# Token rows by indexed gathers and scatters: one load and eight stores become 32 gathers and 32 scatters

## The chip, the cores and the metric

The kernel runs on one core of a Trainium2 chip. The metric is device time in microseconds (us) of one execution. The kernel before took a median of 873.02 us over three runs (870.42 to 873.5). The profile below comes from one further execution, whose span, from the first to the last instruction, is 868.3 us.

Engines are named as in the profile: PE is TensorE, DVE is VectorE, ACT is ScalarE, POOL is GpSimd, SP is SyncE. A DMA moves data between the chip's main memory (HBM) and the on-chip memory (SBUF); 16 DMA engines serve the core.

## The reference, cut to what matters

The input is x of shape (16, 64, 16, 16): 16 images, 64 channels, 256 positions. Six layers follow one another, each added to its input:

```python
x = x + linear_attention(group_norm(x))      # L0: conv block with memory keys, two RMS norms
x = gamma * attention(x) + x                 # L1
t = to_tokens(x)                             # 16 images x 256 tokens x 64 channels
t = t + multi_query_attention(layer_norm(t)) # L2, 8 heads
t = t + mixture_of_experts(layer_norm(t))    # f2: 8 experts, top 2, hidden 256, exact gelu
t = t + attention(layer_norm(t))             # L3
t = t + mixture_of_experts(layer_norm(t))    # f3
return from_tokens(t)
```

All of it is float32. There are 4096 tokens of 64 floats, so one token's row is 256 bytes and the whole is 1 MB.

## The kernel before, in words

The residual stream lives in one SBUF tile, `T` (128 partitions x 32 token tiles x 64 channels). Partition p of token tile n holds one token. Every layer reads `T` and adds its result to it in place. The two HBM tensors that face it, `x_tok` (what `T` starts with) and `out` (what it ends as), have the same layout, partition first: the 32 rows of one partition lie one behind the other, 8 KB in all.

The program is a chain of blocks, one for each phase. In a block each engine has its own list of instructions and they meet through semaphores. A block begins and ends at a barrier: every engine first lets its own instructions drain, signals, and goes on only when all have signalled. So the slowest engine of a block sets when the next one begins.

The phases that matter here:

- **Load and group norm** (the first block of `phase_load_and_norm0`, lines 221 to 350). SP issues all loads on its one hardware queue, in this order: the image `xf` in two halves (L226), constants `con` (L227), small parameters `par` (L228), the first layer's weights (L230), `vm` (L231), `T` (L232), the remaining weights in two halves (L234). DVE waits for `xf` and takes the group norm's statistics (L291); PE waits for five of the loads, up to `vm`, and sums the statistics over channel pairs (L242, L244); DVE scales the weights (L315 to L322) and normalizes `xf` (L334, sixteen instructions); ACT squares (L272), PE sums (L252), DVE inverts (L343) and scales again (L348). ACT at last rounds the remaining weights (L280). POOL has nothing in this block.
- **L0** (the second block, lines 379 to 566). POOL starts with the low part of the rounded weights (L546, one long instruction), then waits for `T`, and for each image adds the layer's result to two token tiles of `T` (L555 to L566). PE, ACT and DVE do the attention.
- **L1, L2, f2, L3** read and write `T` in SBUF alone.
- **f3** (`phase_ffn` with an output). Eight chunks of four token tiles (512 tokens). PE runs two matmuls into and two out of the hidden layer for each of 16 blocks; ACT applies the gelu (L1248); DVE weighs the experts and, when a chunk is done, adds it to `T` (L1358). POOL has two small jobs for each chunk: a power for the gate weights (`gap`, L1395) and the layer norm's application (`norm`, L596 to L602). SP waits for each chunk of `T` and stores it with one DMA of 128 partitions x 1 KB (L1414), and at the end waits until all eight have landed.

The order of each engine's work is written out by hand; no planner stands behind it. SP's queue holds nothing but the loads and the eight stores.

Of the kernel before, what the change touches and what calls it, by code (L numbers as in the profile page):

```python
# [22 lines left out]
ds = bass.ds  # L23

P = 128
B, C, N = 16, 64, 256
TB = N // P
NT = B * TB
# [9 lines left out]
TC = 4  # L38
NC = NT // TC
# [46 lines left out]
def live(b, n):  # L86

    return not isinstance(b, int) or 0 <= b < n
# [26 lines left out]
def build(nc, x_feat, x_tok, weights, small, consts, vmem, out):  # L115
    ctx = ExitStack()
    with ctx:
        def sb(name, shape, dt=F32):
            return ctx.enter_context(nc.sbuf_tensor(name, shape, dt))
# [14 lines left out]
        neg_half = sb("neg_half", [P, TC])  # L134
        euler = sb("euler", [P, TC])
        zero1 = sb("zero1", [P, 1])

        def W(name, a=0, b=None):
            lo, hi = SECTIONS[name]
# [5 lines left out]
        def cst(name):  # L145
# [19 lines left out]

        phase_load_and_norm0(nc, Scope(nc), psum, T, w_raw, w_hl, par, con, sel, vm, neg_half, euler, zero1,
                             prm, cst, x_feat, x_tok, weights, small, consts, vmem,
                             x_in, w0_in, w_in, t_in, ctx, xh, xl, W)
        shared = (st6, mv, ve, rstd, xc, xd, xh, xl)
        counts = phase_small_attention(nc, Scope(nc), sem, "l1", psum, T, shared, W, ident, neg_half, False,  # L170
                              zero1[:, 0:1], zero1[:, 0:1], None, prm("gamma"), float(L1_D) ** -0.5)
# [3 lines left out]
                           out_done)  # L175
        phase_small_attention(nc, Scope(nc), sem, "l3", psum, T, shared, W, ident, neg_half, True,
                              prm("bq"), prm("bk"), prm("bv"), None, float(D3) ** -0.5, counts)
        phase_ffn(nc, sem, "f3", psum, T, shared, W, prm, ident, cst, sel, neg_half, euler, ffn_buffers, out, out_done, counts2)


def phase_load_and_norm0(nc, sb, psum, T, w_raw, w_hl, par, con, sel, vm, neg_half, euler, zero1,
                         prm, cst, x_feat, x_tok, weights, small, consts, vmem,
                         x_in, w0_in, w_in, t_in, ctx, xh, xl, W):

    bank = [psum[:, i, :] for i in range(8)]
    ident = cst("ident")
# [2 lines left out]
    def sem(name):  # L189
        sems.append(nc.alloc_semaphore(name=name))  # L190
        return sems[-1]
# [25 lines left out]
    nrm_max, nrm_rec, xn_done = sem("nrm_max"), sem("nrm_rec"), sem("xn_done")  # L217
    spread = sem("spread")
    w_hi = sem("w_hi")
    PAIRS = B // 2  # L220

    with nc.Block() as block:
        @block.sync
        def _(sp):
            for half in range(2):
                sp.dma_start(xf[half * C:(half + 1) * C, :, :], x_feat).then_inc(x_in, 16)  # L226
            sp.dma_start(con[:, :], consts).then_inc(w0_in, 16)  # L227
            sp.dma_start(par[:, :], small).then_inc(w0_in, 16)  # L228
            for half in range(2):
                sp.dma_start(w_raw[half * C:(half + 1) * C, 0:L0_COLS], weights[:, 0:L0_COLS]).then_inc(w0_in, 16)  # L230
            sp.dma_start(vm[:, :], vmem).then_inc(w0_in, 16)  # L231
            sp.dma_start(T[:, :, :], x_tok).then_inc(t_in, 16)  # L232
            for half in range(2):
                sp.dma_start(w_raw[half * C:(half + 1) * C, L0_COLS:WCOLS],  # L234
                             weights[:, L0_COLS:WCOLS]).then_inc(w_in, 16)

        @block.tensor
        def _(pe):
# [142 lines left out]
    with nc.Block() as block:  # L381
# [160 lines left out]
        @block.gpsimd  # L542
        def _(pool):

            pool.wait_ge(w_hi, 1)
            nc.gpsimd.tensor_tensor(w_hl[C:P, L0_COLS:WCOLS], w_raw[C:P, L0_COLS:WCOLS],  # L546
                                    w_hl[C:P, L0_COLS:WCOLS].bitcast(F32), ALU.subtract).then_inc(w_hi, 1)
            pool.wait_ge(w_hi, 2)
            pool.wait_ge(t_in, 16)

            def step(s, p):

                if live(s - 2, B):
                    pool.wait_ge(s_["omax"], s - 1)
                    nc.gpsimd.tensor_tensor(orn[p][:, :], oss[p][:, :], neg_half[:, 0:TB], ALU.pow).then_inc(s_["orn"], 1)  # L555
                    nc.gpsimd.tensor_tensor(og[p][:, :, :], oo[p][:, :, :],
                                            g2x8[:, :].unsqueeze(1).to_broadcast([P, TB, C]), ALU.mult)\
                        .then_inc(s_["ogain"], 1)
                    pool.wait_ge(s_["orn"], s - 1)
                    pool.wait_ge(s_["ogain"], s - 1)  # L560
                    nc.gpsimd.tensor_tensor(on[p][:, :, :], og[p][:, :, :],
                                            orn[p][:, :].unsqueeze(2).to_broadcast([P, TB, C]), ALU.mult)\
                        .then_inc(s_["onorm"], 1)
                    pool.wait_ge(s_["onorm"], s - 1)
                    tb = T[:, ds(2 * s - 4, TB), :]
                    nc.gpsimd.tensor_tensor(tb, tb, on[p][:, :, :], ALU.add).then_inc(s_["t1"], 1)  # L566
            steps(pool, 3, B - 1, B + 2, step)
# [533 lines left out]
    }  # L1101


def phase_ffn(nc, sem, tag, psum, T, shared, W, prm, ident, cst, sel, neg_half, euler, buf, out, out_done, counts=None):


    bank = [psum[:, i, :] for i in range(8)]
# [28 lines left out]
    with nc.Block() as block:  # L1136
# [248 lines left out]
        def _(pool):  # L1385
# [11 lines left out]
            def step(c, p):  # L1397
                if live(c + 1, NC):
                    gap(c + 1)
                if live(c + 2, NC):  # L1400
                    norm(c + 2, p)

            norm(0, 0)
            norm(1, 1)
            gap(0)
            steps(pool, 2, NC - 2, NC, step)

        if out is not None:
            @block.sync
            def _(sp):  # L1410

                with sp.Fori(0, NC) as c:
                    wait(sp, "t", c + 1)
                    sp.dma_start(out[:, ds(c * TC, TC), :], T[:, ds(c * TC, TC), :]).then_inc(out_done, 16)  # L1414
                sp.wait_ge(out_done, 16 * NC)
    return s_


# [92 lines left out]
```

## Time and profile before

| what | value |
|---|---|
| time, median of 3 runs | 873.02 us (870.42 to 873.5) |
| span of the profiled execution | 868.3 us |
| PE busy | 740.8 us, 85% |
| DVE busy | 571.4 us, 66% |
| ACT busy | 530.7 us, 61% |
| POOL busy | 218.4 us, 25% |
| DMA moved | 9.85 MB: 8.29 read, 1.05 written, the rest instructions |

The span runs from the first instruction to the last; 873.02 less 868.3 leaves 4.7 us of the median around it. Busy shares are means over the whole span, in which one phase after another has its own limit. DMA engines are busy in the first two of 40 slices (0 to 43 us) and hardly at all afterwards. DMA-issuing instructions are not counted as busy on their engine.

### The profile page before, as it was taken

The page shows a single profiled execution, that of the slowest core. Times are in us where ns is not written, and L with a number is a line of the kernel's source. Part 1 is how long each engine was busy: PE and PEld are TensorE (multiplying, and loading weights), DVE is VectorE, ACT ScalarE, POOL GpSimd, SP SyncE. Part 2 cuts the span into 40 slices and gives each one's busy share as a digit, 9 for nine tenths or more (in the row PEclk, how much of TensorE's full clock was granted, in tenths as well). Part 3 has the DMA queues.
Part 4 walks back from the last instruction along what each step waited for, and adds up shares of the span by engine and source line. Part 5 has one row for each costly group of instructions (what it writes and reads, how often), then busy time and mean ns, then how long its engine had stood idle before and what let it go on. Part 6 is the DMA issues. An engine that isn't in the chain of part 4 may idle for free. (4 is left out here: it accounts for less than half of the span.)

```text
span 868.3 us, 14874 instructions
## 1 busy us (share of the span) xinstructions
PE 740.8 (85%) x4244; PEld 494.9 (57%) x4244; DVE 571.4 (66%) x1752; ACT 530.7 (61%) x1360; POOL 218.4 (25%) x405
## 2 busy tenths in 40 slices
PE   0628986896899999999669999999589589999997
PEld 0316875795767777777445454554389444555453
DVE  3589893685899999999535555552588545555542
ACT  0415552673788888888546666666177356666664
POOL 0052444100343443443221112110432212211100
PEclk9968685897999999999969999999689789999999
DMA  9500000000000000000000000000000000000000
GB/s 265 117 0 1 0 0 2 1 0 2 1 2 1 0 0 0 0 0 1 2 0 1 2 1 1 0 1 0 1 2 0 1 1 7 7 8 6 6 7 12
DMA packets 2115, 9.85 MB, mean 11 GB/s; under 512 B 276, under 2 KB 1432, under 8 KB 1560
## 3 DMA queue, kind: packets, MB, share of 16 engines
q1 hardware_dynamic: 2072, 9.34, 4.2%
q8 instruction: 20, 0.33, 0.2%
q14 instruction: 23, 0.19, 0.1%
HBM read 8.29 MB, written 1.05 MB: 11 GB/s over the span
## 5 line engine op out<-in xcount | busy, mean ns | idle before, releaser
L1248 ACT ACTIVATE ff_h<-psum,par 128x512 f32<-128x512 f32 x256 | 174.5, 688 | 106.5 <-PE psum L1172 104.8
L1182 PE MATMUL psum<-ff_h,par 128*64 128x512 f32 x512 | 138.7, 620 | 0.1
L962 ACT ACTIVATE l_pr<-psum,l_nm 128x256 f32<-128x256 f32 x256 | 118.5, 484 | 4.1 <-DVE l_nm L998 4.0
L1171 PE MATMUL psum<-xh,w_hl 128*128 128x512 f32 x256 | 115.7, 452 | 0.0
L1172 PE MATMUL psum<-xl,w_hl 128*128 128x512 f32 x256 | 102.8, 401 | 0.0
L1342 DVE TENSOR_TENSOR ff_part<-psum,ff_yb 128x512 f32<-128x512 f32 x48 | 33.2, 692 | 94.2 <-ACT ff_yb L1239 94.1
L596 POOL TENSOR_TENSOR rstd<-ve,neg_half 128x4 f32<-128x4 f32 (+1 forms) x40 | 35.5, 888 | 219.8 <-DVE ve L591 219.8
L1171 PEld LDWEIGHTS psum<-xh,w_hl 128*128 128x128 f32 x256 | 49.3, 193 | 71.8 <-ACT ff_h L1248 66.5
L995 DVE TENSOR_REDUCE l_sm<-psum 128x4 f32<-128x1024 f32 x64 | 78.2, 1222 | 3.4 <-PE psum L871 1.7
L883 PE MATMUL psum<-l_pr,l_wz 128*64 128x256 f32 x512 | 69.3, 391 | 1.3 <-POOL l_wz L1062 1.3
L870 PE MATMUL psum<-l_kh,l_qh 128*128 128x256 f32 x256 | 67.7, 296 | 0.8 <-ACT l_pr L962 0.8
L1062 POOL TENSOR_TENSOR l_wz<-par,l_rz 128x128 f32<-128x128 f32 x128 | 48.6, 402 | 73.8 <-DVE l_rz L991 73.3
L871 PE MATMUL psum<-l_kl,l_qh 128*128 128x256 f32 x256 | 64.6, 284 | 0.0
L1395 POOL TENSOR_TENSOR ff_ex<-euler,ff_dm 128x4 f32<-128x4 f32 x16 | 16.1, 1007 | 190.7 <-DVE ff_dm L1274 190.7
L962 ACT ACTIVATION_READ_ACCUMULATOR l_pr<-psum,l_nm 128x1 f32 x256 | 54.8, 214 | 0.0
L1172 PEld LDWEIGHTS psum<-xl,w_hl 128*128 128x128 f32 x256 | 49.5, 193 | 5.8
L943 ACT CAST l_qh<-psum 128x512 fp32r<-128x512 f32 x64 | 37.7, 589 | 23.4 <-PE psum L860 23.4
L1182 PEld LDWEIGHTS psum<-ff_h,par 128*64 128x64 f32 x512 | 25.5, 136 | 44.5 <-issue 39.1
L985 DVE TENSOR_TENSOR l_qh<-psum,l_qh 64x512 fp32r<-64x512 f32 x64 | 44.5, 695 | 9.6 <-ACT l_qh L943 7.5
L870 PEld LDWEIGHTS psum<-l_kh,l_qh 128*128 128x128 f32 x256 | 49.4, 193 | 1.7 <-issue 1.6
L859 PE MATMUL psum<-xh,w_hl 128*128 128x256 f32 x128 | 40.1, 335 | 11.7 <-DVE l_qh L985 10.7
L871 PEld LDWEIGHTS psum<-l_kl,l_qh 128*128 128x128 f32 x256 | 49.6, 194 | 0.0
(208 smaller groups left out, 1664.9 us busy)
## 6 DMA issues: line engine op xcount, KB each, us to landing
w_raw<-weights SPq DMA_DIRECT2D x2, 1508.0 KB, 26.6
xf<-x_feat SPq DMA_DIRECT2D x2, 1024.0 KB, 9.7
par<-small SPq DMA_DIRECT2D x1, 1312.0 KB
T<-x_tok SPq DMA_DIRECT2D x1, 1024.0 KB, 16.2
out<-T SPq DMA_DIRECT2D x8, 128.0 KB, 1.8
con<-consts SPq DMA_DIRECT2D x1, 499.5 KB
w_raw<-weights SPq DMA_DIRECT2D x2, 96.0 KB
vm<-vmem SPq DMA_DIRECT2D x1, 2.0 KB
```

Of the source, the lines that this page charges most:

```text
L859: nc.tensor.matmul(o, w, xh[bp][:, 0:N], start=True, stop=False)
L870: nc.tensor.matmul(unit(c % 2, u), w, kh[bp][:, :], start=True, stop=False)
L871: last = nc.tensor.matmul(unit(c % 2, u), w, kl[bp][:, :], start=False, stop=True)
L883: last = nc.tensor.matmul(G[i][par * C:(par + 1) * C, :], wz[c][:, par, a, :], pr[c][:, par * TB + a, :], start=(half == 0 and a == 0), st ...
L962: last = nc.scalar.activation(pr[c][:, u, :], unit(c % 2, u), ACT.Exp, bias=nm[c][:, u:u + 1], scale=SCALE, accum_out=z[c][:, u:u + 1])
L985: nc.vector.tensor_tensor(qh[c % 2][C:P, :], Q[C:P, :], qh[c % 2][C:P, :].bitcast(F32), ALU.subtract).then_inc(cs["qlo"][c], 1)
L995: nc.vector.tensor_reduce(sm[c][:, :], S_ALL[c % 2], AX, ALU.max).then_inc(cs["max"][c], 1)
L1062: last = nc.gpsimd.tensor_tensor(wz[c][:, par, :, :], wo4[:, :, c % 2, :], rz[c][:, par * TB:(par + 1) * TB].unsqueeze(2).to_broadcast([P, ...
L1171: nc.tensor.matmul(HP[i % 2], w, xh[p][:, :], start=True, stop=False)
L1172: nc.tensor.matmul(HP[i % 2], w, xl[p][:, :], start=False, stop=True).then_inc(s_["h"], 1)
L1182: nc.tensor.matmul(Y[g % 2][u * C:(u + 1) * C, :], w2[:, b * C:(b + 1) * C], f["h"][(2 * m + u) % 4][:, :], start=(m % HB == 0), stop=(m % ...
L1248: nc.scalar.activation(f["h"][j % 4][:, :], HP[j % 2], ACT.Gelu, bias=b1[:, block_of(j):block_of(j) + 1]).then_inc(s_["gelu"], 1)
```

## The change

The one load of `T` and the eight stores of `out` are replaced. A small tile `rows` is filled by POOL with p x 32 + n in partition p, column n: the number of the row of `x_tok` (seen as 4096 rows of 256 bytes) that belongs there. In the load block POOL then issues 32 gathers, one for each token tile, each of which fetches the 128 rows that column n names. In f3, POOL issues four scatters for each chunk, each of which writes 128 rows of one token tile to the rows that the column names. SP no longer loads `T` and stores nothing. POOL's wait for `T` in L0 becomes a wait for all 32 gathers, and the last wait for the stores moves from SP to POOL. POOL's steps in f3, a loop before, are written out.

```diff
+        rows = sb("rows", [P, NT], mybir.dt.uint32)
...
             sp.dma_start(vm[:, :], vmem).then_inc(w0_in, 16)
-            sp.dma_start(T[:, :, :], x_tok).then_inc(t_in, 16)
             for half in range(2):
...
+        @block.gpsimd
+        def _(pool):
+            nc.gpsimd.iota(rows[:, :], [[1, NT]], base=0, channel_multiplier=NT).then_inc(rows_set, 1)
+            pool.wait_ge(rows_set, 1)
+            for n in range(NT):
+                nc.gpsimd.indirect_dma_start(out=T[:, n, :], out_offset=None,
+                                             in_=x_tok.rearrange("p n c -> (p n) c"),
+                                             in_offset=bass.IndirectOffsetOnAxis(ap=rows[:, n:n + 1], axis=0))\
+                    .then_inc(t_in, 16)
...
             pool.wait_ge(w_hi, 2)
-            pool.wait_ge(t_in, 16)
+            pool.wait_ge(t_in, 16 * NT)
...
                 if live(c + 2, NC):
                     norm(c + 2, p)
+                if out is not None and live(c - 1, NC):
+                    store(c - 1)
+
+            def store(c):
+                wait(pool, "t", c + 1)
+                for j in range(TC):
+                    nc.gpsimd.indirect_dma_start(out=out.rearrange("p n c -> (p n) c"),
+                                                 out_offset=bass.IndirectOffsetOnAxis(ap=rows[:, TC * c + j:TC * c + j + 1], axis=0),
+                                                 in_=T[:, TC * c + j, :], in_offset=None).then_inc(out_done, 16)
...
-            steps(pool, 2, NC - 2, NC, step)
-
-        if out is not None:
-            @block.sync
-            def _(sp):
-
-                with sp.Fori(0, NC) as c:
-                    wait(sp, "t", c + 1)
-                    sp.dma_start(out[:, ds(c * TC, TC), :], T[:, ds(c * TC, TC), :]).then_inc(out_done, 16)
-                sp.wait_ge(out_done, 16 * NC)
+            if out is None:
+                steps(pool, 2, NC - 2, NC, step)
+            else:
+                for c in range(NC + 1):
+                    step(c, c % 2)
+                pool.wait_ge(out_done, 16 * NT)
```

POOL at the program's start, before (const-uint8-127 is a constant of the program; L546 is in the second block):

```order
L1503 MEMSET const-uint8-127 128x1
L542 UNCONDITIONAL_BRANCH
L546 ISA
L546 TENSOR_TENSOR w_hl<-w_raw,w_hl 64x6032
L555 TENSOR_TENSOR orn<-oss,neg_half 128x2
```

The same place now (L240 and L243 are in the first block, L557 is what L546 was):

```order
L1520 MEMSET const-uint8-127 128x1
L238 UNCONDITIONAL_BRANCH
L240 ISA
L240 IOTA rows 128x32
L243 DMA T<-x_tok,rows 128x64 x32
L224 UNCONDITIONAL_BRANCH
L553 UNCONDITIONAL_BRANCH
L557 TENSOR_TENSOR w_hl<-w_raw,w_hl 64x6032
L566 TENSOR_TENSOR orn<-oss,neg_half 128x2
```

Thirty-two DMA issues and the numbering of the rows now stand ahead of the barrier at the first block's end (the branch at L224), where POOL had come with nothing to do.

SP at the program's start, before:

```order
L226 DMA xf<-x_feat 64x4096 x2
L227 DMA con<-consts 128x999
L228 DMA par<-small 128x2624
L230 DMA w_raw<-weights 64x384 x2
L231 DMA vm<-vmem 4x128
L232 DMA T<-x_tok 128x2048
L234 DMA w_raw<-weights 64x6032 x2
```

And SP's whole list now:

```order
L225 UNCONDITIONAL_BRANCH
L228 DMA xf<-x_feat 64x4096 x2
L229 DMA con<-consts 128x999
L230 DMA par<-small 128x2624
L232 DMA w_raw<-weights 64x384 x2
L233 DMA vm<-vmem 4x128
L235 DMA w_raw<-weights 64x6032 x2
L224 UNCONDITIONAL_BRANCH
```

Only the load of `T`, the last but two of the loads, has left the queue at the start; what stood ahead of it stands where it stood.

POOL at the end of f3, before (L1395 is `gap`, L596 to L602 are `norm`):

```order
L1395 TENSOR_TENSOR ff_ex<-euler,ff_dm 128x4
L1118 REGISTER_ALU
L596 TENSOR_TENSOR rstd<-ve,neg_half 128x4
L597 ISA
L597 TENSOR_TENSOR xc<-T,mv 128x256
L602 TENSOR_TENSOR xd<-xc,rstd 128x4x64 x2
L95 REGISTER_ALU
L95 COMPARE_AND_BRANCH
L1395 TENSOR_TENSOR ff_ex<-euler,ff_dm 128x4
L1136 UNCONDITIONAL_BRANCH
```

The same place now (L1406 is `gap`, L607 to L613 are `norm`):

```order
L1406 TENSOR_TENSOR ff_ex<-euler,ff_dm 128x4
L607 TENSOR_TENSOR rstd<-ve,neg_half 128x4
L608 TENSOR_TENSOR xc<-T,mv 128x256
L613 TENSOR_TENSOR xd<-xc,rstd 128x4x64 x2
L1419 DMA out<-T,rows 4096x64 x4
L1406 TENSOR_TENSOR ff_ex<-euler,ff_dm 128x4
L1419 DMA out<-T,rows 4096x64 x12
L1147 UNCONDITIONAL_BRANCH
```

Four scatters stand between each chunk's `norm` and the next `gap`; the last twelve are those of three chunks, and behind the last four nothing is left but the wait for their landing.

## Rows read from the trace of the kernel before

**Rows 1.** The page's chain that ended last: shares of the span by engine.

```profile
PE 19%; DVE 1%; POOL 0%; issue 0%; ACT 0%; POOLq 0%
```

**Rows 2.** Waits, 0 to 130 us: who waited for whom, us in total, times, longest.

```profile
POOL w_hl L546 <- SPq L381: 46.9, 1, 46.9
PEld psum L242 <- DMA vm<-vmem: 19.3, 1, 19.3
DVE gst L291 <- DMA xf<-x_feat: 12.4, 1, 12.4
```

**Rows 3.** Timeline 0 to 110 us: start, duration, engine, line, operation, [idle before].

```profile
0.75 1.18 SPq L226 DMA_DIRECT2D xf<-x_feat  x2
...
4.87 0.38 SPq L232 DMA_DIRECT2D T<-x_tok  x1
5.29 1.12 SPq L234 DMA_DIRECT2D w_raw<-weights  x2
...
18.99 0.18 DVE L296 TENSOR_TENSOR gsum<-gst 128x16 f32<-128x16 f32 x1
...
21.96 0.42 DVE L315 CAST sel<-con 128x512 fp32r<-128x512 f32 x1
...
24.23 5.26 DVE L334 TENSOR_SCALAR xf<-xf,grs,gnd 128x256 f32<-128x256 f32 x16
...
35.13 0.37 ACT L276 ACTIVATE nrm<-psum 16x256 f32<-16x256 f32 x1 [1.13 <-PE psum L252]
...
35.83 5.22 ACT L280 CAST w_hl<-w_raw 128x6032 fp32r<-128x6032 f32 x1 [0.32 <-DMA w_raw<-weights]
```

**Rows 4.** Timeline around the first barrier, 47 to 48.5 us.

```profile
46.31 0.69 DVE L348 TENSOR_TENSOR xf<-xf,psum 128x512 f32 x1
...
47.40 12.88 POOL L546 TENSOR_TENSOR w_hl<-w_raw,w_hl 64x6032 fp32r<-64x6032 f32 x1 [46.94 <-SPq L381]
...
47.80 12.75 DVE L476 TENSOR_TENSOR xl<-xf,xh 128x256 fp32r<-128x256 f32 x1 [0.33 <-ACT xh L436]
```

**Rows 5.** POOL's first use of `T`'s wait, in its timeline 0 to 80 us.

```profile
73.06 0.71 POOL L555 TENSOR_TENSOR orn<-oss,neg_half 128x2 f32<-128x2 f32 x1 [12.79 <-DVE oss L539]
```

**Rows 6.** DMA issues of the page: count, KB each, median us from issue to landing.

```profile
w_raw<-weights SPq DMA_DIRECT2D x2, 1508.0 KB, 26.6
T<-x_tok SPq DMA_DIRECT2D x1, 1024.0 KB, 16.2
```

**Rows 7.** DMA queue in 850 to 868.4 us (two stores): packets, MB, share of 16 engines.

```profile
q1 hardware_dynamic: 288, 0.26, 4.2%
```

**Rows 8.** The line of the stores, L1414: duration ns min/median/max; landing us.

```profile
L1414 SPq DMA_DIRECT2D out<-T x8: 338/339/365, 726.8 to 866.0; - x8
...
DMA to landing us min/median/max: 1.8/1.8/2.4
```

**Rows 9.** POOL's timeline in f3, 800 to 868 us.

```profile
813.89 1.01 POOL L1395 TENSOR_TENSOR ff_ex<-euler,ff_dm 128x4 f32<-128x4 f32 x1 [12.76 <-DVE ff_dm L1274]
...
820.56 1.19 POOL L602 TENSOR_TENSOR xd<-xc,rstd 128x256 f32<-128x256 f32 x2
834.51 1.01 POOL L1395 TENSOR_TENSOR ff_ex<-euler,ff_dm 128x4 f32<-128x4 f32 x1 [12.76 <-DVE ff_dm L1274]
```

**Rows 10.** Timeline of the end, 840 to 870 us.

```profile
849.52 0.42 DVE L1358 TENSOR_TENSOR T<-psum,T 128x256 f32<-128x256 f32 x1 [2.17 <-PE psum L1190]
...
865.41 0.42 DVE L1358 TENSOR_TENSOR T<-psum,T 128x256 f32<-128x256 f32 x1 [1.20 <-PE psum L1190]
```

**Rows 11.** Stretches: us, busy us of PE, PEld, DVE, ACT, POOL, clock, DMA share, GB/s.

```profile
15.00:20.00 5.00, 0.58 (x2) 0.50 (x2) 4.20 (x15) 0.00 (x0) 0.00 (x0) 1.00 0.98 372
35.00:40.00 5.00, 2.45 (x11) 1.85 (x11) 3.03 (x4) 4.54 (x2) 0.00 (x0) 1.00 0.00 0
```

More of the change, by code:

```diff
@@ L167, in build @@
                              prm, cst, x_feat, x_tok, weights, small, consts, vmem,
-                             x_in, w0_in, w_in, t_in, ctx, xh, xl, W)
+                             x_in, w0_in, w_in, t_in, ctx, xh, xl, W, rows)
         shared = (st6, mv, ve, rstd, xc, xd, xh, xl)
@@ L177, in build @@
                               prm("bq"), prm("bk"), prm("bv"), None, float(D3) ** -0.5, counts)
-        phase_ffn(nc, sem, "f3", psum, T, shared, W, prm, ident, cst, sel, neg_half, euler, ffn_buffers, out, out_done, counts2)
+        phase_ffn(nc, sem, "f3", psum, T, shared, W, prm, ident, cst, sel, neg_half, euler, ffn_buffers, out, out_done, counts2, rows)
 def phase_load_and_norm0(nc, sb, psum, T, w_raw, w_hl, par, con, sel, vm, neg_half, euler, zero1,
                          prm, cst, x_feat, x_tok, weights, small, consts, vmem,
-                         x_in, w0_in, w_in, t_in, ctx, xh, xl, W):
+                         x_in, w0_in, w_in, t_in, ctx, xh, xl, W, rows):
     bank = [psum[:, i, :] for i in range(8)]
@@ L219, in phase_load_and_norm0 @@
     w_hi = sem("w_hi")
+    rows_set = sem("rows_set")
     PAIRS = B // 2
@@ L1101, in ffn_alloc, with phase_ffn @@
     }
-def phase_ffn(nc, sem, tag, psum, T, shared, W, prm, ident, cst, sel, neg_half, euler, buf, out, out_done, counts=None):
+def phase_ffn(nc, sem, tag, psum, T, shared, W, prm, ident, cst, sel, neg_half, euler, buf, out, out_done, counts=None, rows=None):
     bank = [psum[:, i, :] for i in range(8)]
```

## The prediction

> **What bounds the kernel now.** I read the chain of waits first, then the timeline at the two places where the change works: the load block (0 to 47 us) and the last chunk (849 to 868 us). The chain shows PE ahead of all others and no DMA in it [rows 1]; the middle of the kernel, which works on `T` in SBUF, is not touched. So two things count: when the first barrier opens, and what lies between the last addition to `T` and the end.
>
> The load block hangs on data first and on a chain of computation afterwards. DVE starts when `xf` has landed, having waited 12.4 us, and PE's first matmul starts at 19.3 us, when the loads up to `vm` are there [rows 2]; the statistics that it needs as well were ready at 18.99 + 0.18 = 19.17 [rows 3]. Both limits bite at the same time, so either one's delay moves the chain. From there to DVE's last scaling, which ends at 46.31 + 0.69 = 47.0 us, it is computation [rows 4]. POOL waits idle for that barrier, 46.9 us [rows 2]. DMA engines are full while the loads last (share 0.98 at 15 to 20 us) and empty from 35 us on [rows 11].
>
> At the end, the last addition to `T` is over at 865.41 + 0.42 = 865.83 us [rows 10], the store is issued at 866.0 and lands 1.8 us later [rows 8], which makes the span's 868.3.
>
> **The change part by part.** The price that decides is POOL's time for issuing one indexed DMA of 128 rows; call it d. No such instruction is in the trace. From below it is bounded by SP's issue of a hardware DMA, 0.34 us [rows 8]; from above by a DMA that must land before the next is issued, 2.4 us, the longest landing of a store [rows 8]. The row nearest in kind is a small instruction that POOL works out in software, 1.01 us [rows 9]. I take d = 1.1 and keep 0.34 and 2.4 for the range.
>
> *POOL in the load block.* It can start at about 0.75 us, as SP does [rows 3]; the numbering of the rows I put at one more small POOL instruction, so the first gather starts near 1.9 us. Thirty-two of them end at 1.9 + 32 x 1.1 = 37.1 us. The barrier opens at 47.0 or later, so all of it is hidden, with 9.9 us to spare. The cover is gone when d exceeds (47.0 - 1.9) / 32 = 1.41 us; each 0.1 us beyond costs 3.2 us. Cost: 0 at my d, up to 1.9 + 76.8 - 47.0 = 31.7 us at d = 2.4.
>
> *The gathers among the loads.* What is taken from SP's queue gives nothing back: `T` stood behind all that PE's first matmul waits for [rows 3], and the weights behind it, landing at about 5.3 + 26.6 = 31.9 us [rows 6], were wanted by ACT at 35.5 (35.13 + 0.37) [rows 3]. What is added runs beside the loads on full DMA engines. Two stores, 256 rows of 1 KB, took 4.2% of 16 engines over 18.4 us, 12.4 us of engine time, or 48 ns a row [rows 7]. A row of 256 bytes then takes between a quarter of that, 12 ns, and all of it; 128 rows on 16 engines are 8 each, so a gather takes 0.10 to 0.39 us of every engine. By 19.3 us POOL has issued (19.3 - 1.9) / 1.1 = 16 gathers: 1.6 to 6.2 us of delay if the engines serve them as they come, and about nothing if long rows of the other queue hold them back. I take 0.20 us, the middle in ratio: 16 x 0.20 = 3.2 us, on the path. A gain is excluded, since nothing ahead of that point becomes shorter. The weights' landing moves to 31.9 - 3.9 + 32 x 0.20 = 34.4 us (3.9 is `T`'s megabyte of the 8.29 that moved in 31.9 us), and ACT then wants them at 38.7: still covered.
>
> *The wait for `T`.* POOL now waits for 32 gathers ahead of its first addition. Behind this wait stand POOL's L0 steps and, through them, DVE. It is reached at 73.06 us [rows 5], 36 us after the last issue; even 10 us of backlog in the queue is covered. Cost 0.
>
> *Scatters within f3.* They stand on POOL between `norm`, which ends at 821.75, and the next `gap`, which starts at 834.51 [rows 9]: 12.8 us for 4 x 1.1 = 4.4. The cover ends at d = 3.2. The chunk before the last is ready at 849.94 [rows 10], its scatters are issued by 854.4, and POOL is free long before 865.83. Cost 0. SP loses its loop, which nothing waited for.
>
> *The end.* Four scatters follow one another after 865.83: about 0.1 + 4.4 us of issue, and then the landing of the last, for which I take 2.4 us, the longest of the stores, since there are shorter and more rows. That makes 872.7, or 4.4 us more than 868.3. With d = 0.34 and 1.8 us of landing it is 869.1, +0.8; with d = 2.4 it is 877.9, +9.6.
>
> The sum: 0 + 3.2 + 4.4 = 7.6 us on a span of 868.3 gives 875.9, and with the 4.7 us that lay around the span of the median, 873.0 + 7.6 = 880.6 us.
>
> The Trainium skill, "DMA: Bandwidth & Descriptors", Rules for kernel authors, advises against many small transfers, since below 64 KB a DMA is mostly overhead; its section Anatomy of one DMA gives about 2.0 us plus bytes / 436e3 for each. By that, paid one after another, 32 gathers of 32 KB would be an estimated 66 us, and the result that of the first rival; the store's landing of 1.8 us agrees in size, and whether such times add up no row here shows.
>
> **The rivals.**
>
> *POOL becomes the bound of the load block.* If an indexed issue costs more than 1.41 us (1.51 where the loads are late by 3.2 us too), the barrier waits for POOL. At d = 2.0 the issue ends at 65.9 us, 18.9 us after 47.0, and the end costs 0.1 + 8.0 + 2.4 - 2.5 = 8.0 us: 873.0 + 26.9 = 899.9. For it: POOL needs 1.01 us even for four columns [rows 9], and here it has 128 rows to work out. Against it: twice that would be needed.
>
> *Issues at the hardware's price: not slower.* If POOL issues in 0.5 us and the long rows of the other queue hold the gathers back, the load block keeps its time, and the end costs 0.1 + 2.0 + 1.8 - 2.5 = 1.4 us: 874.4, within what can be told from no change (0.5%, 4.4 us). The point from which it decides: load delay plus end under 4.4 us, so d under 1.1 with no delay, under 0.4 with 3.2. For it: SP's 0.34 us for the same 128 partitions [rows 8]. Against it: POOL has no row near that price.
>
> *DVE and POOL shut each other out.* Beside POOL's weight subtraction of 12.88 us, a DVE instruction of 128x256 with two inputs from SBUF took 12.75 us [rows 4]: the two can wait for each other for the whole of an instruction. If an indexed issue does the same to DVE's copies and scalings from 21.96 us on (three on the weights and constants, sixteen of L334) [rows 3], each of them can wait for one gather. Late by 3.2 us, at 25.2, some 21 gathers are out and 11 left, so 11 x 1.1 = 12.1 us. Part of it hides: L334 ends at 29.5, but PE's sums last until ACT's square root follows them at 35.13 [rows 3]; with L334 12.1 us later and about 2 us for the last square and sums the path grows by 41.6 + 2 - 35.1 = 8.5 us. 873.0 + 7.6 + 8.5 = 889.1. Against it: that pair read two inputs each, these read one.
>
> The Trainium skill, "SBUF — State Buffer", SBUF: two separate sides, says that GpSimd cannot write the descriptors of its DMAs while DVE runs a copy in a two-port mode, and that whichever comes first holds the shared ports for its whole instruction. By that rule this rival would be what happens; rows 4 agree for two-input instructions, and no row here has a DMA issue of POOL.
>
> **How the numbers follow.** Forecast (880.6): 0.42. POOL as bound: 0.25. Hardware's price: 0.20. Shut out: 0.13. The forecast's own range, with load delay 0 to 6.2 and the end at d from 0.9 to 1.4, is 877 to 885. The range over all cases goes from 875, which leaves out half of the third case, to 900, which leaves out somewhat less than half of the first rival: 875 to 900. Slower by over 0.5% (above 877.4) are the forecast but for some 0.03, the first rival and the third: 0.77. Within 0.5%: 0.03 and the hardware's price but for 0.02, so 0.21. Faster: 0.02, as nothing on the path gets shorter.
>
> **What would show it.** In the profile after: POOL's queue holds 32 gather issues, whose spacing is d; they should end near 37 us, well ahead of the barrier. DVE's first statistics and PE's first matmul should start some 3 us later than 12.4 and 19.3. L334's sixteen should still take 5.3 us; if they stretch, it is the shut-out. POOL's weight subtraction should start near 50 us, released by DVE; if right after POOL's own last gather, POOL is the bound. After the last addition to `T` the four scatters and one landing should take some 7 us. The period of a chunk in f3, 20.6 us between two `gap`s [rows 9], should not change. The forecast is wrong if d lies outside 0.9 to 1.4 us, or if `xf` lands on time.

## The result and the profile after

The changed kernel took a median of 883.29 us (883.01 to 884.32, four runs) beside 873.26 us (870.42 to 873.97, four runs) of the kernel before on the same chip: a ratio of 1.0125, 95% interval 1.0105 to 1.0145, or 10.9 us more (9.2 to 12.7). The medians lie 10.0 us apart; an excess or a gain below is taken from such a ratio unless it is said otherwise. The forecast was 880.6 us, slower by 7.6. The profiled execution took 883.51 us with a span of 881.2, against 868.3 before: 12.9 us more in this pair. Lines from L213 on have moved down by 11, so L546 of before is L557, L334 is L345, and L1358 is L1369.

The chain that ended last is PE's as in [rows 1], with the last scatters as its one new piece; of the DMA issues (KB each, median us to landing) these answer to [rows 6] and [rows 8]:

```profile
PE 19%; DVE 1%; POOL 1%; issue 0%; ACT 0%; POOLq 0%
...
w_raw<-weights SPq DMA_DIRECT2D x2, 1508.0 KB, 26.9
...
out<-T,rows POOLq DMA_INDIRECT x32, 2.2
```

The load block first. POOL's timeline (start us, duration us, engine, line, operation, [idle before]) shows the gathers and the subtraction behind the barrier:

```profile
0.84 0.15 POOL L240 IOTA rows<- 128x32 uint32 x1 [0.40 <-POOLq L1520]
1.64 1.12 POOL L243 DMA_INDIRECT T<-x_tok,rows  x1 [0.65 <-POOL rows L240]
...
24.30 1.08 POOL L243 DMA_INDIRECT T<-x_tok,rows  x1 [0.30 <-issue]
...
40.81 0.94 POOL L243 DMA_INDIRECT T<-x_tok,rows  x1 [0.30 <-issue]
51.69 12.88 POOL L557 TENSOR_TENSOR w_hl<-w_raw,w_hl 64x6032 fp32r<-64x6032 f32 x1 [9.93 <-SPq L392]
```

A gather takes 0.94 us and is followed by 0.30 us in which POOL waits for nothing that the profile shows, so d is 1.25 us. The thirty-two end at 41.75 us; the subtraction starts at 51.69 in place of 47.40 [rows 4]. The block's own line, L224, says who was last at that barrier (operation and count: duration ns min/median/max, first and last start us):

```profile
L224 POOLq DRAIN  x1: 17887/17887/17887, 26.7 to 26.7; - x1
...
L224 DVEq DRAIN  x1: 545/545/545, 50.9 to 50.9; - x1
```

A drain's start is that of its sequencer, which runs ahead of the engine; its end counts. POOL's ends at 26.7 + 17.9 = 44.6 us, DVE's at 51.4, so DVE opened the barrier. But POOL's drain ends 2.8 us after its last gather, a term that stood in no sum. Against the barrier of before (47.15 us) only 2.5 us of cover were left.

Why DVE was late: the waits (who for whom: us in total, times, longest), then the timeline of all engines.

```profile
PE psum L253 <- DMA vm<-vmem: 20.5, 1, 20.5
...
DVE gst L302 <- DMA xf<-x_feat: 12.6, 1, 12.6
```

```profile
25.68 5.26 DVE L345 TENSOR_SCALAR xf<-xf,grs,gnd 128x256 f32<-128x256 f32 x16
...
37.05 0.37 ACT L287 ACTIVATE nrm<-psum 16x256 f32<-16x256 f32 x1 [1.13 <-PE psum L263]
37.33 5.20 ACT L291 CAST w_hl<-w_raw 128x6032 fp32r<-128x6032 f32 x1
...
39.57 5.92 PE L272 MATMUL psum<-nri,con 128*128 128x256 f32 x13 [2.55 <-DVE nri L354]
```

`xf` came 0.2 us later than in [rows 2], `vm` 1.2 us later; the scaling starts 1.45 us later than in [rows 3] and takes the same 5.26 us; ACT's square root (L287) is 1.9 us later. Between that root and the barrier another 2.4 us are lost. The stretches (us, busy us of PE, PEld, DVE, ACT, POOL, granted clock, DMA share, GB/s) show where:

```profile
35.00:40.00 5.00, 2.45 (x10) 1.04 (x10) 2.02 (x2) 3.58 (x3) 3.78 (x5) 0.89 0.41 71
40.00:45.00 5.00, 5.00 (x13) 3.92 (x13) 1.38 (x2) 2.53 (x1) 1.45 (x2) 0.50 0.07 19
```

In 35 to 40 us PE is as busy as in [rows 11], but from 38.9 to 45.7 us it was granted 0.50, the lower of its two levels (1.2 GHz), where the kernel before had 1.00 until 50 us. L272's matmuls lie in that stretch and DVE waits for them. The second stretch in the kernel before, where PE got through 20 matmuls in place of 13:

```profile
40.00:45.00 5.00, 4.39 (x20) 3.14 (x19) 3.03 (x5) 1.05 (x1) 0.00 (x0) 1.00 0.00 2
```

The DMA queues in 0 to 20.5 us, up to PE's first matmul (packets, MB, share of 16 engines):

```profile
q1 hardware_dynamic: 636, 4.63, 87.3%
q0 software_dynamic: 348, 0.36, 6.8%
```

At 32 packets a gather (2048 for the kernel's 64 indexed DMAs) 348 are 10.9 gathers' worth of the fifteen issued; 6.8% of 20.5 us is 1.4 us of each engine, 0.13 us for a gather.

In f3 the scatters hide:

```profile
819.95 1.04 POOL L1406 TENSOR_TENSOR ff_ex<-euler,ff_dm 128x4 f32<-128x4 f32 x1 [7.51 <-DVE ff_dm L1285]
...
827.98 1.31 POOL L1419 DMA_INDIRECT out<-T,rows  x1 [0.17 <-issue]
...
840.59 1.04 POOL L1406 TENSOR_TENSOR ff_ex<-euler,ff_dm 128x4 f32<-128x4 f32 x1 [7.51 <-DVE ff_dm L1285]
```

The period is 20.6 us as in [rows 9], and POOL still has 7.5 us of the 12.8 idle. The end does not hide, in the timeline and in the rows of f3's block line, L1147:

```profile
871.51 0.42 DVE L1369 TENSOR_TENSOR T<-psum,T 128x256 f32<-128x256 f32 x1 [1.20 <-PE psum L1201]
872.21 0.96 POOL L1419 DMA_INDIRECT out<-T,rows  x1 [11.16 <-DVE T L1369]
...
876.00 0.96 POOL L1419 DMA_INDIRECT out<-T,rows  x1 [0.31 <-issue]
```

```profile
L1147 POOLq COMPARE_BRANCH  x1: 38/38/38, 878.2 to 878.2; - x1
L1147 POOLq DRAIN  x1: 2676/2676/2676, 878.3 to 878.3; - x1
```

From the last addition to `T` (871.93 us) to the span's end are 9.3 us, against 2.5 [rows 10]: 0.3 to the first issue, 4 x 0.96 + 3 x 0.30 = 4.7 of issue, 1.3 until the last has landed, 2.7 for POOL's drain, 0.3 for the rest. Of the 12.9 us, 6.8 are this end, and 6.1 were already lost at the last addition (871.51 for 865.41), 4.35 of them at the first barrier. The other 1.75 came behind it, 1.0 in L0 (97.7 us from barrier to barrier for 96.7) and 0.75 later; their cause is not shown.

### The profile page after: what moved, and what is told of

Same layout as the page of the kernel before. It is cut to its first block and busy times, and to the rows that moved or that the text cites. A ratio compares the mean times of both kernels' runs of the same rounds, so it can differ in the third digit from the quotient of the medians.

```text
span 881.2 us, 14872 instructions
## 1 busy us (share of the span) xinstructions
PE 745.4 (85%) x4244; PEld 498.6 (57%) x4244; DVE 572.7 (65%) x1752; ACT 530.1 (60%) x1360; POOL 280.6 (32%) x470
## 3 DMA queue, kind: packets, MB, share of 16 engines
q0 software_dynamic: 2048, 2.10, 0.9%
## 5 line engine op out<-in xcount | busy, mean ns | idle before, releaser
L607 POOL TENSOR_TENSOR rstd<-ve,neg_half 128x4 f32<-128x4 f32 (+1 forms) x40 | 35.5, 886 | 219.9 <-DVE ve L602 219.9
L1073 POOL TENSOR_TENSOR l_wz<-par,l_rz 128x128 f32<-128x128 f32 x128 | 48.5, 400 | 74.2 <-DVE l_rz L1002 73.8
L1406 POOL TENSOR_TENSOR ff_ex<-euler,ff_dm 128x4 f32<-128x4 f32 x16 | 16.3, 1017 | 164.3 <-DVE ff_dm L1285 164.3
L1193 PEld LDWEIGHTS psum<-ff_h,par 128*64 128x64 f32 x512 | 25.5, 136 | 44.5 <-issue 40.1
## 6 DMA issues: line engine op xcount, KB each, us to landing
w_raw<-weights SPq DMA_DIRECT2D x2, 1508.0 KB, 26.9
```

The costliest lines, as they stand in the source:

```text
L1073: last = nc.gpsimd.tensor_tensor(wz[c][:, par, :, :], wo4[:, :, c % 2, :], rz[c][:, par * TB:(par + 1) * TB].unsqueeze(2).to_broadcast([P, ...
L1193: nc.tensor.matmul(Y[g % 2][u * C:(u + 1) * C, :], w2[:, b * C:(b + 1) * C], f["h"][(2 * m + u) % 4][:, :], start=(m % HB == 0), stop=(m % ...
```

## The experiments

Ratios are to the kernel before in the same sitting, with 95% intervals; "the end" is always the time from the end of the last addition to `T` to the end of the span.

**The two halves apart: gathers_alone and scatters_alone.** The first keeps the gathers and lets SP store as before; the second keeps the scatters and lets SP load `T`.

```diff
+                with sp.Fori(0, NC) as c:          # gathers_alone
+                    wait(sp, "t", c + 1)
+                    sp.dma_start(out[:, ds(c * TC, TC), :], T[:, ds(c * TC, TC), :]).then_inc(out_done, 16)
...
+            sp.dma_start(T[:, :, :], x_tok).then_inc(t_in, 16)          # scatters_alone
```

> The 32 gathers as in the changed kernel, the eight stores on SP as before. Theory: the changed kernel's loss has two parts, a late load block (4.3 us at the first barrier and 6.1 us by the last addition to T) and a slow end (9.3 us after that addition against 2.4). This kernel keeps the first alone: last addition to T near 871.9 us, span near 874.4, some 6 us over the kernel before. Rival, that the scatters inside f3 cost the time between: then the last addition comes near 870 us or earlier. Rival of the forecast's sum: 3.2 us alone, span near 871.5.

> The load of T on SP as before, the 32 scatters as in the changed kernel (POOL still numbers the rows). Theory: the load block keeps its time (first barrier at 47.2 us), the last addition to T comes at 865.8, and the end takes 9.3 us: span near 875.1, 6.9 us over the kernel before. Rival: the scatters shut DVE or the layer norm out inside f3; then the last addition comes later than 866.5 us and the chunk period exceeds 20.6 us.

Gathers alone: 876.8 us, 1.0042 (1.0016 to 1.0068). Scatters alone: 879.98 us, 1.0081 (1.0055 to 1.0106). The two excesses, 3.7 and 7.1 us, add up to what the whole change costs (10.9); that the parts interact does not show, though each excess is uncertain by more than 2 us. Gathers alone cost less than the 6 us expected. The end is 9.35 us with scatters alone and 2.6 with gathers alone: all of the end is the scatters'. With gathers alone PE's first matmul starts at 20.46 us, as late as in the change, but the barrier opens at 48.65, 1.5 us late in place of 4.35, with a granted clock of 1.00 until then:

```profile
40.00:45.00 5.00, 4.55 (x21) 3.37 (x20) 2.75 (x5) 2.11 (x1) 1.76 (x2) 1.00 0.08 21
```

And the trace of scatters alone shows something that no theory of the gathers allows for. Its stretch:

```profile
35.00:40.00 5.00, 2.45 (x8) 1.59 (x7) 2.02 (x2) 4.41 (x2) 0.00 (x0) 0.77 0.00 0
```

There the clock falls in the load block with no gather in it, and the barrier opens at 48.85 us though PE's first matmul is early (19.07).

**Is the load delay the gathers' place in the queue: gathers_behind_loads.** Twenty gathers, issued only when the loads for PE's first matmul have landed; SP loads the other twelve tiles.

```diff
+            pool.wait_ge(w0_in, 80)
-            for n in range(NT):
+            for n in range(20):
```

> 20 of the 32 gathers, which POOL holds back until the first five loads have landed (19.3 us); SP loads the other 12 token tiles at the old place in its queue. Theory: the gathers' traffic is what made PE's first matmul late by 1.2 us (20.5 against 19.3); here it is on time at 19.3. The gathers end at 19.4 + 20 x 1.25 = 44.4 and the drain at 47.3, so the first barrier opens at 47.2 to 47.8. The last addition to T then comes near 866.5 and the span near 876, the end being as slow as in the changed kernel. Rival, that the loss in the load block comes from POOL and DVE shutting each other out (gathers now stand beside all of DVE's scaling): PE's first matmul is on time, but the barrier opens at 50 us or later.

879.61 us, 1.0077 (1.0048 to 1.0107), that is, 4 us below the change and no further from the kernel before than scatters alone. In its timeline:

```profile
19.06 0.58 PE L256 MATMUL psum<-gsum,con 128*128 128x16 f32 x2 [19.06 <-DVE gsum L310]
...
47.50 12.88 POOL L560 TENSOR_TENSOR w_hl<-w_raw,w_hl 64x6032 fp32r<-64x6032 f32 x1 [3.12 <-SPq L395]
```

The first matmul now waits for DVE's statistics and no longer for a load, and the barrier opens where it did before. In this execution, at a granted clock of 1.00, the twenty gathers beside DVE's scalings cost nothing: the delay that gathers bring by themselves is that of their traffic ahead of `vm`.

**Is it the bytes or the number of issues: rows_of_1kb.** Eight gathers and eight scatters, each of 128 rows of 1 KB.

```diff
-            for n in range(NT):
-                nc.gpsimd.indirect_dma_start(out=T[:, n, :], out_offset=None,
+            for n in range(NC):
+                nc.gpsimd.indirect_dma_start(out=T[:, TC * n:TC * n + TC, :].rearrange("p k c -> p (k c)"), out_offset=None,
```

> Four token tiles at a time: 8 gathers and 8 scatters of 128 rows of 1 KB, in place of 32 and 32 of 256 bytes. Theory: an issue costs by its count of rows and not by their length, so each still takes 0.94 us and starts 1.25 us after the one before; gathers end near 1.6 + 8 x 1.25 = 11.6 us. At the end one scatter stands instead of four, so 3 x 1.26 = 3.8 us go: the end takes 5.5 us. In the load block fewer, longer rows: if the engine time of short rows is what delays PE's first matmul, it comes back from 20.5 toward 19.3 us. Span 877 or less; near 872 if the load block recovers too. Rival, that an issue costs by its bytes: 32 issues' worth remains, the spacing grows toward 5 us and the end stays at 9 us.

876.78 us, 1.0031 (1.0001 to 1.0061). An issue takes the same 0.95 us and 0.30 us for four times the bytes, so POOL does not pay by the byte (whether by the issue or by its 128 rows, no run here tells); the eight are out by 11.5 us. But PE's first matmul did not come back toward 19.3 us, as the expectation hoped; it is later still, 21.57 us. The gathers' queue in 0 to 20.5 us:

```profile
q0 software_dynamic: 384, 1.05, 15.5%
```

All of `T`'s megabyte has come by then, where with short rows only 0.36 MB had: the slow issue of short rows had shielded the loads. The end has one scatter, takes 4.0 us (5.5 expected), and its drain is short:

```profile
L1147 POOLq DRAIN  x1: 716/716/716, 873.6 to 873.6; - x1
```

**What if the cover is gone: gathers_twice.** 32 more gathers into a spare tile behind the first 32; POOL waits for them too.

```diff
+            for n in range(NT):
+                nc.gpsimd.indirect_dma_start(out=spare[:, n, :], out_offset=None,
```

> The 32 gathers are issued a second time into a spare tile that nothing reads, behind the first 32. Theory: POOL's issue then ends at 1.6 + 64 x 1.25 = 81.6 us, its drain takes 2.9 us more, and the first barrier opens near 84.6 instead of 51.5: 33 us more, span near 914. That would show that POOL binds the load block from the point at which its issue and drain outlast DVE. Rival, that a barrier waits for the issue on the queue alone: the queue was past the gathers at 26.7 us in the changed kernel, so the barrier would stay at 52 to 55 us, and only POOL's weight subtraction would start late.

924.45 us in a single run. POOL's timeline, then the row of POOL's drain:

```profile
80.92 0.95 POOL L250 DMA_INDIRECT spare<-x_tok,rows  x1 [0.30 <-issue]
87.45 12.88 POOL L564 TENSOR_TENSOR w_hl<-w_raw,w_hl 64x6032 fp32r<-64x6032 f32 x1 [5.58 <-SPq L399]
```

```profile
L226 POOLq DRAIN  x1: 20255/20255/20255, 66.9 to 66.9; - x1
```

Now POOL is the bound, as the first rival had it for d above 1.41, and DVE waits 39.0 us at the barrier. The last gather ends at 81.87 us and the drain 5.3 us later, at 87.15: twice the gathers, about twice the drain. The span, 921.3 us, is 7 us above the 914 expected; 2.4 of it is the drain, longer than expected, and the rest, behind the barrier, was not followed up.

**The end: last_store_by_sp and last_wait_by_sp.** The first gives the last chunk to one store of SP; the second keeps POOL's four scatters but lets SP wait for their landing, so that POOL goes straight into its drain.

```diff
+                sp.dma_start(out[:, (NC - 1) * TC:NT, :], T[:, (NC - 1) * TC:NT, :]).then_inc(last_out, 16)          # last_store_by_sp
...
-                pool.wait_ge(out_done, 16 * NT)          # last_wait_by_sp
+            def _(sp):
+                sp.wait_ge(out_done, 16 * NT)
```

> The changed kernel, but the last chunk is stored by one DMA on SP, and SP takes the last wait. Theory: what the end costs is the four issues after the last addition and POOL's drain behind them; both go, so the end takes 2.4 us again and the span falls by 6.9 us to about 874.3. POOL's drain then begins near 861 us and is over long before the end. Rival, that scatters anywhere make the end slow (a drain that starts over at the block's end, or HBM still busy): the end stays at 5 us or more.

> The changed kernel, but SP and not POOL waits for the scatters' landing at the end, so POOL reaches its drain when its last issue is over (876.96 us) and not when it has landed (878.2). Theory A: the drain is work of POOL of about 2.7 us that begins when POOL comes to it; it then ends near 879.7 and the span falls by 1.3 us to about 879.9. Theory B: the drain waits for something that follows the landing; it then ends near 881.0 whenever it begins, and takes some 4 us instead of 2.7; span unchanged at 881.2.

Last store by SP: 876.37 us, 1.004 (1.0022 to 1.0059), the end 2.4 us: what the end had cost is back, and what is left is what gathers alone cost. Last wait by SP: 883.06 us, 1.0104 (1.0076 to 1.0132), which the times alone cannot tell from the change; in the trace the end is 7.9 us in place of 9.3. The rows of its block line:

```profile
L1147 POOLq DRAIN  x1: 7652/7652/7652, 873.1 to 873.1; - x1
...
L1147 SPq COMPARE_BRANCH  x1: 33/33/33, 879.3 to 879.3; - x1
```

The last issue ends at 878.09 us, SP sees the landing at 879.3, and POOL's drain ends at 873.1 + 7.65 = 880.75, 2.7 us after the issue. So here the drain is not a wait for the data: it ends 1.5 us after they have landed, and it takes as long behind the last issue as it took behind the landing. Moved beside the landing, it hides the landing's 1.3 us.

**What the drain counts: drain_before_last.** The drains so far: 0.72 us with 8 indexed DMAs in the block, 2.4 with 28 (last store by SP), 2.68 with 32 (with or without gathers earlier), 5.3 with 64. A line through 8 and 32 is 0.06 + 0.082 for each. Here one drain of POOL is added behind the scatters of the last chunk but one.

```diff
                 if out is not None and live(c - 1, NC):
                     store(c - 1)
+                    if c - 1 == NC - 2:
+                        nc.gpsimd.drain()
```

> The changed kernel with one drain of POOL added behind the scatters of the last chunk but one, where POOL is idle. So far POOL's drain at the end of f3 took 0.72 us where 8 scatters stood ahead of it (rows of 1 KB), 2.37 us with 28 (last store by SP) and 2.68 us with 32, the same with and without 32 gathers earlier in the kernel. Theory A, the drain pays about 0.08 us for each indexed DMA issued since the drain before it: the added drain takes some 2.4 us in POOL's idle time near 865 us, the last one some 0.4 us, the end (from the end of the last addition to T to the end of the span) shrinks from 9.3 to about 7.0 us and the time to about 881.0 us. Theory B, the price is one of the block or of the program and not of what was issued since: the last drain stays near 2.7 us, the end at 9.3 us and the time at 883.3 us. Nothing before 860 us should differ under either.

881.22 us, 1.0092 (1.0058 to 1.0127). The interval holds the change's 1.0125, so the trace decides, with the rows of the two drains:

```profile
L1416 POOLq DRAIN  x1: 7362/7362/7362, 856.5 to 856.5; - x1
...
L1147 POOLq DRAIN  x1: 381/381/381, 878.7 to 878.7; - x1
```

The added one ends at 863.9 us, 2.4 after the 28th scatter, where POOL is idle; the last one takes 0.38 us for four, and the end 7.0 us. The price is one for each indexed DMA issued since the drain before it, as theory A had it. The line is a least, however: where gathers are still landing, the drain lasts longer. With the eight long rows of rows_of_1kb in the load block, this row

```profile
L224 POOLq DRAIN  x1: 16355/16355/16355, 4.7 to 4.7; - x1
```

ends at 21.1 us, 9.5 us after the last issue (11.5) and 1 us after the last packet (20.1), where the line gives 0.7. In the same way the drain ended 6.9 us after the eighth gather of long_rows_behind_loads (last packet at 35.6 us, drain's end at 36.3), and 2.3 us after the twentieth of gathers_behind_loads (the line: 1.7). In change_with_drain_and_16 it ended 3.9 us after the 32nd (2.7), for which no cause is seen. How the drain waits for data was not followed up.

**Does a late chain lower the clock: before_dve_late.** The kernel before, with one dummy reciprocal of some 1.4 us on DVE ahead of the scaling.

```diff
+            dve.wait_ge(late_set, 1)
+            nc.vector.reciprocal(late2[:, :], late[:, :])
```

> The kernel before, no gathers or scatters; DVE does one more reciprocal of 128x200 just ahead of its normalization of xf, about 1.4 us of work whose result nothing reads. This puts the chain as late as in the changed kernel (L334's place there: 25.7 us against 24.2). Theory: the rest of the load block's loss, about 2.4 us between 39 and 46 us, where PE's granted clock was 0.50 in the changed kernel and 1.00 before, comes from the chain's lateness and not from the gathers: PE's clock falls here too, the first barrier opens near 51 instead of 47.2, and the span is 4 to 6 us longer than before. Rival: the gathers themselves lower the clock; here it stays at 1.00 until the barrier, which opens at 48.6, and the span grows by about 1.4 us.

873.57 us, 1.0000 (0.9977 to 1.0023): the theory of that expectation missed. The scaling starts at 25.45 us, nearly as late as after the change, the clock stays at 1.00 until the barrier, and the barrier opens at 47.75 us. In this execution lateness alone did not lower the clock, and the time of ten runs leaves no room for the 4 to 6 us that the theory asked for; 0.6 us at the barrier cannot be seen in it.

**DVE and POOL on the same memory: subtraction_in_16.** The pair in [rows 4] on which the third rival rested, in the kernel before: POOL's subtraction cut into 16 pieces.

```diff
-            nc.gpsimd.tensor_tensor(w_hl[C:P, L0_COLS:WCOLS], w_raw[C:P, L0_COLS:WCOLS],
-                                    w_hl[C:P, L0_COLS:WCOLS].bitcast(F32), ALU.subtract).then_inc(w_hi, 1)
+            cut = [L0_COLS + (WCOLS - L0_COLS) * i // 16 for i in range(17)]
+            for i in range(16):
+                cols = slice(cut[i], cut[i + 1])
+                nc.gpsimd.tensor_tensor(w_hl[C:P, cols], w_raw[C:P, cols],
+                                        w_hl[C:P, cols].bitcast(F32), ALU.subtract).then_inc(w_hi, 1)
+                pool.wait_ge(w_hi, 2 + i)
```

> The kernel before (no indexed DMA) with POOL's subtraction of 64x6032, 12.88 us long, cut into 16 of 64x377, one after another. Beside it DVE's xl of 128x256 took 12.75 us where the next of its kind took 0.43, and PE's first L0 matmul came at 60.6 us. Theory A, the two shut each other out by the instruction: xl takes at most one piece and itself, 0.8 + 0.4 = 1.2 us, PE's first L0 matmul comes near 49.5 us, and L0 starts some 11 us earlier, of which up to 0.8 us a step is lost as long as pieces remain (until about 62 us): gain of 6 to 11 us, time 862 to 867 us. Theory B, POOL holds DVE out over all its pieces, as they follow each other closely: xl still takes 12 us or more and the time stays at 873 us or rises by the gaps. Theory C, the wait is not the shared access but L0 is bound by POOL, which needs its pieces done and its T ahead of its own L0 steps: xl is short, but the path moves to POOL, and the gain is under 3 us.

860.72 us, 0.9879 (0.9847 to 0.9911): 10.6 us faster than the kernel before (7.8 to 13.4), 12.5 between medians. The timeline:

```profile
47.36 17.43 POOL L549 TENSOR_TENSOR w_hl<-w_raw,w_hl 64x377 fp32r<-64x377 f32 x16 [46.91 <-SPq L381]
...
47.77 0.85 DVE L476 TENSOR_TENSOR xl<-xf,xh 128x256 fp32r<-128x256 f32 x1 [0.33 <-ACT xh L436]
48.68 0.19 PEld L389 LDWEIGHTS psum<-xh,w_hl 128*128 128x128 f32 x1 [2.96 <-DVE xl L476]
...
64.87 0.71 POOL L558 TENSOR_TENSOR orn<-oss,neg_half 128x2 f32<-128x2 f32 x1
```

`xl` takes 0.85 us in place of 12.75, L0's first matmul starts at 48.7 us in place of 60.6, and POOL's first L0 step moves from 73.06 [rows 5] to 64.87. That first step now waits for POOL's own pieces (17.4 us instead of 12.9, with no idle time before `orn`); from the second on POOL waits for DVE again. Of the 11.9 us by which PE's start moved L0 as a whole keeps 96.7 - 86.0 = 10.7, from barrier to barrier. The gain is that of theory A, by the ratio and by the trace inside its range of 6 to 11 us. The Trainium skill, "SBUF — State Buffer", SBUF: two separate sides, says that the port pair that DVE and GpSimd share is an exclusive lock for a whole instruction; for two-input instructions this pair of traces agrees, 12.75 us beside one long instruction and 0.85 beside short ones.

**Two versions of the change with all this: change_with_drain_and_16 and long_rows_behind_loads.** The first is the change with the added drain and the 16 pieces. The second has 8 gathers and 8 scatters of 1 KB rows, the gathers behind the first loads, and the 16 pieces.

```diff
+            pool.wait_ge(w0_in, 80)          # long_rows_behind_loads
             for n in range(NC):
```

> The changed kernel (gathers and scatters of 256-byte rows as they are) with the drain ahead of the last chunk and POOL's subtraction in 16 pieces. Theory A, the terms add, as they lie in different stages: 873.2 + 10.9 (the change) - 2.3 (the drain) - 12.5 (the pieces) = 869.3 us, so below the kernel before. Rival, the pieces give less here, since the barrier opens later and POOL's pieces and its L0 steps meet at another place: 873 us or more. The trace is also a further one with gathers among the loads: in five so far the barrier opened at 48.6 to 51.7 us, the later the lower the granted clock was between 38 and 46 us; the rival, that the gathers delay it by themselves, wants a late barrier at full clock too.

> All tokens by indexed DMAs, but 8 gathers and 8 scatters of 1 KB rows, the gathers behind the loads that PE's first matmul waits for, and POOL's subtraction in 16 pieces. Theory A: the gathers cost nothing (8 issues from about 19.5 us on end near 29.5 us, the barrier opens near 47.3 us), the one scatter of the end costs the 1.5 us that it did with rows of 1 KB (end 4.0 in place of 2.5 us), and the pieces give 12.5: 873.2 + 1.5 - 12.5 = 862.2 us. Rival, a gather costs by its bytes and takes the same from the weights, which now land later and delay ACT: barrier at 49 us or later and 864 us or more.

The first: 869.78 us, 0.9956 (0.9924 to 0.9988), with 869.3 expected of added terms. The second: 865.4 us, 0.9908 (0.9871 to 0.9946), above the 862.2 expected, which lies within the interval. Time and barrier are those of the rival (864 and 49 us or more), but not by its cause. In its trace PE's first matmul starts at 19.11 us and ACT's cast of the weights follows its root at once (36.00 us), so neither the loads nor the weights are late; the barrier opens at 49.05 us all the same, in a block whose stretch is

```profile
35.00:40.00 5.00, 2.45 (x8) 1.60 (x6) 2.02 (x2) 4.28 (x2) 0.00 (x0) 0.79 0.01 4
```

as in scatters alone. The best kernel of the study stays the one before with 16 pieces.

## Why the forecast came out near, and where its steps failed

*d.* Taken at 1.1 us, measured 1.25 (0.94 and a gap of 0.30), inside the 0.9 to 1.4 given. The end of the gathers at 41.75 us for 37.1 follows from it. The step "all of it is hidden" held, but its cover was counted wrongly: POOL's drain of 2.8 us stands between the last gather and the barrier, so at the barrier of before the cover ends at (47.15 - 2.8 - 1.64) / 32 = 1.33 us, not at 1.41. gathers_twice shows the bound that lies behind it. The estimate of 66 us by the Trainium skill ("DMA: Bandwidth & Descriptors", Anatomy of one DMA) for transfers one after another did not come about here: only the issue, 40.1 us for 32, adds up, and the transfers overlap.

*The gathers among the loads.* That their traffic delays a load which binds was right, but the term, 16 x 0.20 = 3.2 us, was too large: 10.9 gathers at 0.13 us, 1.4 us, and PE's first matmul came 1.2 us later. The place was wrong too. The forecast let `xf` and DVE's first statistics be late by 3 us, and named `xf` on time as a sign that it is wrong; `xf` came 0.2 us later, so by its own sign this step failed, and the delay fell on `vm`, behind it. gathers_behind_loads took it away. The barrier was then late by 4.35 us instead of 3.2, of which 2.4 came behind ACT's root, in a stretch at the lower clock that no step had; at full clock, with gathers alone, it was 1.5 us late. That 3.2 us lies near what gathers alone cost in time (3.7) is therefore luck: the traffic gave less than half of it.

*The wait for `T`, the weights, the scatters within f3.* At 0, as said: weights after 26.9 us for 26.6 [rows 6], and behind a later root ACT no longer waits for them; the period of f3 is 20.6 us.

*The end.* This is the term that was mis-sized: 4.4 us forecast, 6.8 measured. Issue and landing together came to 6.3 us for the 6.9 forecast; what was missing is POOL's drain, 2.7 us. The step that fails is "and then the landing of the last": it took the landing for the last thing in the program, as it is for SP's store (SP's drain takes 7 ns), while an engine that has issued indexed DMAs pays for them once more where its block ends.

*The sum.* 7.6 us forecast, 10.9 measured by the ratio, 10.0 between medians: too little at the end by 2.7 (scatters alone cost 7.1), and in the load block by 0.5 (gathers alone cost 3.7, with an interval of 1.4 to 5.9 us). The addition to the median was loose as well: the 4.7 us "around the span" are 2.3 us in the profiled execution after (883.51 - 881.2), and 1.8 to 3.5 in every execution whose span is on record; the rest was most likely the distance of the profiled execution of before from its median.

*The rivals.* POOL as bound did not happen, with 6.9 us between its drain and the barrier as it came. Issue at the hardware's price did not: 1.25 against SP's 0.34 [rows 8]. DVE and POOL shutting each other out did not: L345's sixteen still take 5.26 us, the longest gather beside DVE's copies of weights and constants takes 1.08 us for 0.94 (1.17 in gathers_behind_loads), and the longest beside the sixteen 0.99. What [rows 4] show is real, and large, but it was already there before, in another place.

*Open.* The lower clock at 38 to 46 us. With gathers among the loads it came in four traces of eight, and DVE reached the barrier at 50.5 to 51.7 us there, against 47.8 to 49.1 in the four at full clock; without them it came in two of six (48.8 and 49.0 us, against 47.1 to 47.75). It needs no gathers, and a chain made late in before_dve_late kept full clock; whether gathers make it more likely, these counts do not tell. Beside it, stages that no kernel here touches differ from execution to execution: the one after L0 took 63.7 us in the kernel before, 63.8 after and 66.1 with gathers alone. This is why 3.7 us of gathers alone cannot be split further by one trace.

## What to carry to other kernels

Price an indexed DMA three times: where its engine issues it (1.25 us here, whatever the length of a row), where its packets stand ahead of a load that someone waits for, and where the issuing engine's block ends (0.08 us for each issued since the last drain, and more while gathers are still landing). Fewer and longer rows, issued behind the loads that bind, took most of this away: by the ratios of long_rows_behind_loads and subtraction_in_16, 2.5 us were left of 10.9, with some 4 us of uncertainty. A drain put into idle time took 2.3 us off the end. And when a profile shows an instruction thirty times its usual length beside a long one of another engine, try cutting the long one: here that was worth about as much as the whole change cost (10.6 us beside 10.9).

## What the runs showed of the hardware that was not expected

- POOL's drain: 0.38 us with 4 indexed DMAs issued since the drain before, 0.72 with 8, 2.68 with 32, 5.3 with 64. Where gathers were still landing it lasted longer: 9.5 us beyond the last of eight issues with rows of 1 KB.
- The price of an indexed issue does not go by bytes: 0.95 us for 128 rows of 256 bytes and for 128 rows of 1 KB.
- On the DMA engines an indexed gather of 128 rows of 256 bytes took 0.13 us of each, less than the 0.20 of the forecast.
- One DVE instruction waited 12 us for a POOL instruction in the kernel before; sixteen short ones in its place let it through in 0.85 us, and the time fell by 1.2%.
